# Starts of the last two expert layers: remainders on VectorE, a second bank for turned rows, filler products, one product per gate spread

### Which function is being tuned?

```python
def _L2_ffn_ref(x, w_gate, w1, w3, w2):
    logits = xt @ w_gate                                  # 8 experts
    top_logits, sel = jax.lax.top_k(logits, 2)
    probs = jax.nn.softmax(top_logits, axis=-1)
    h = silu(einsum('td,edh->eth', xt, w1)) * einsum('td,edh->eth', xt, w3)
    y = einsum('eth,ehd->etd', h, w2)
...
def _L3_ffn_ref(x, ...):
    shared_out = silu(sg) * su @ shared_down_w.T
    topk_idx, w, _ = _route(xf, router_w, correction_bias)   # 4 of 16, by groups
    combine = zeros((S, E)).at[arange(S)[:, None], topk_idx].add(w)
    h = silu(einsum('sc,ech->esh', xf, gate_w)) * einsum('sc,ech->esh', xf, up_w)
    hw = h * combine.T[:, :, None]
    routed = einsum('esh,ehc->sc', hw, down_w)
...
x = x + _L2_ffn_ref(_layernorm(x), ...)
x = x + _L3_xattn_ref(_layernorm(x), ctx_1024, ctx_1024, ...)
x = x + _L3_ffn_ref(_layernorm(x), ...)
```

### What was edited?

- In both dense layers, the remainder of the first 512 tokens is formed on DVE after the 16 normalised rows; in the last layer `w_lo` too. POOL forms the other remainders.
- Turned rows alternate between `ps_t` and a bank of `ps_y`.
- In `l2f`, ACT rounds the weights of the last four experts after the copies of the rows. In `l3f` the rounding of `spread` moves behind them.
- PE gets products whose results nobody reads: two at the end of each of the three attention stages, eight at the end of the stage before `l2f` (`mlstm`), two at the start of `l2f`, three at the start of `l3f`.
- In `l3f` the gates are turned in 48 columns, a copy in rows 0 to 15 that becomes `hi` and one in rows 32 to 47 that becomes `lo`, and one product of 48 rows spreads both. Each spread product for the next block stands ahead of the down products of its step, not behind.

```diff
@@ attention, at the end of PE's work
+                pe.wait_ge(s["sub_ready"], NT)
+                for n in range(2):
+                    nc.tensor.matmul(ps_s[:, 0, :], ident, ctxT[:, 0:512], start=True, stop=True)
@@ mlstm, at the end of PE's work
+                for done, count in ((s["root_ready"], 1), (s["scaled0"], 1), (s["scaled0"], 2), (s["scaled1"], 2)):
+                    pe.wait_ge(done, count)
+                    for n in range(2):
+                        nc.tensor.matmul(ps_g[:], ident, ctxT[:, 0:512], start=True, stop=True)
@@ both dense layers (l2f with two idle products, l3f with three)
+        turned = [ps_t[:], ps_y[:, 0, :]]
+        idle = ps_y[:, 1, :]
...
+                dve.wait_ge(s["x_hi_ready"], 1)
+                dve.wait_ge(s["xT_ready"], 1)
+                nc.vector.tensor_tensor(split.x_lo[:, 0:512], xT[:, 0:512], split.x_hi[:, 0:512], ALU.subtract
+                                        ).then_inc(s["x_lo0_ready"], 1)
...
-                    nc.scalar.copy(split.x_hi[:, r], ps_t[:]).then_inc(s["x_hi_ready"], 1)
-                    nc.scalar.copy(xT[:, r], ps_t[:]).then_inc(s["xT_ready"], 1)
+                    nc.scalar.copy(split.x_hi[:, r], turned[q % 2]).then_inc(s["x_hi_ready"], 1)
+                    nc.scalar.copy(xT[:, r], turned[q % 2]).then_inc(s["xT_ready"], 1)
...
+                for n in range(2):
+                    nc.tensor.matmul(idle, ident, g["ctxT"][:, 0:512], start=True, stop=True)
                 for q in range(4):
-                    if q >= 1:
-                        pe.wait_ge(s["xT_ready"], q)
+                    if q >= 2:
+                        pe.wait_ge(s["xT_ready"], q - 1)
                     for k in range(4):
...
-                        mm = nc.tensor.transpose(ps_t[:, P * k:P * k + P], xn[:, t, :], ident)
+                        mm = nc.tensor.transpose(turned[q % 2][:, P * k:P * k + P], xn[:, t, :], ident)
@@ top2_experts (l2f), POOL
-                for e in range(2):
-                    split_weights(e)
-                for q in range(4):
+                split_weights(0)
+                pool.wait_ge(s["x_lo0_ready"], 1)
+                split_weights(1)
+                for q in range(1, 4):
@@ grouped_experts (l3f), DVE
+                dve.wait_ge(s["w_hi_ready"], 1)
+                nc.vector.tensor_tensor(split.w_lo[:], weights[:, 0:2 * NF * P], split.w_hi[:], ALU.subtract
+                                        ).then_inc(s["w_lo_ready"], 1)
@@ grouped_experts, POOL
-                pool.wait_ge(s["w_hi_ready"], 1)
-                nc.gpsimd.tensor_tensor(split.w_lo[:], weights[:, 0:2 * NF * P], split.w_hi[:], ALU.subtract
-                                        ).then_inc(s["w_lo_ready"], 1)
-                for q in range(4):
+                nc.gpsimd.memset(gate48[:], 0.0).then_inc(s["cleared"], 1)
+                pool.wait_ge(s["w_lo_ready"], 1)
+                for q in range(1, 4):
@@ grouped_experts, the spread
-                    nc.tensor.matmul(ps_c[:, n % 2, :], rows, gate_hi[:, b, :], start=True, stop=False)
-                    nc.tensor.matmul(ps_c[:, n % 2, :], rows, gate_lo[:, b, :], start=False, stop=True
+                    nc.tensor.matmul(ps_c[:, n % 2, :], rows, gates[:, b, :], start=True, stop=True
                                      ).then_inc(s["c_ready"], 1)
...
                     for k in range(4):
+                        if b + 1 < NB:
+                            spread_gate(b + 1, k)
                         for f in range(NR):
                             mm = product(b, k, f, False, k == 3 and f == NR - 1)
-                        if b + 1 < NB:
-                            spread_gate(b + 1, k)
```

More of the change, by code:

```diff
@@ L65, in host_constants @@
             r[4 * q + e, q, 32 * e:32 * e + 32] = 1
+            r[32 + 4 * q + e, q, 32 * e:32 * e + 32] = 1
     add("spread", r)
@@ L1893, in top2_experts @@
         ps_r = ps(f"{tag}_ps_r", [P, 512])
-        names = ("xn_ready", "xT_ps_ready", "xT_ready", "x_hi_ready", "x_lo_ready", "w_hi_ready", "w_lo_ready",
+        turned = [ps_t[:], ps_y[:, 0, :]]
+        idle = ps_y[:, 1, :]
+        names = ("xn_ready", "xT_ps_ready", "xT_ready", "x_hi_ready", "x_lo0_ready", "x_lo_ready", "w_hi_ready", "w_lo_ready",
                  "logits_ready", "step", "exp_in", "exp_out", "g_ready", "u_ready", "act_ready", "h_ready",
@@ L2007, in _ @@
                 stats_on_scalar(act)
-                for e in range(4, E):
-                    round_weights(e)
                 for q in range(4):
@@ L2012, in _ @@
                     r = slice(512 * q, 512 * q + 512)
-                    nc.scalar.copy(split.x_hi[:, r], ps_t[:]).then_inc(s["x_hi_ready"], 1)
-                    nc.scalar.copy(xT[:, r], ps_t[:]).then_inc(s["xT_ready"], 1)
+                    nc.scalar.copy(split.x_hi[:, r], turned[q % 2]).then_inc(s["x_hi_ready"], 1)
+                    nc.scalar.copy(xT[:, r], turned[q % 2]).then_inc(s["xT_ready"], 1)
+                for e in range(4, E):
+                    round_weights(e)
                 def hidden(b, e):
@@ L2055, in up @@
                         pe.wait_ge(s["w_lo_ready"], e + 1)
-                        pe.wait_ge(s["x_lo_ready"], 1)
+                        pe.wait_ge(s["x_lo0_ready"], 1)
                     elif e == 0:
-                        pe.wait_ge(s["x_lo_ready"], 4)
+                        pe.wait_ge(s["x_lo_ready"], 3)
                     for f in range(NF):
@@ L2101, in grouped_experts @@
         sg = sb(f"{tag}_sg", [P, 2, 512])
-        spread = sb(f"{tag}_spread", [E, NR * P], F32R)
+        spread = sb(f"{tag}_spread", [3 * E, NR * P], F32R)
         warm = sb(f"{tag}_warm", [P, 1])
-        gate_hi = sb(f"{tag}_gate_hi", [E, NB, 512], F32R)
-        gate_lo = sb(f"{tag}_gate_lo", [E, NB, 512], F32R)
+        gates = sb(f"{tag}_gates", [3 * E, NB, 512], F32R)
+        lower = slice(2 * E, 3 * E)
         gate = sb(f"{tag}_gate", [P, NT, E])
+        gate48 = sb(f"{tag}_gate48", [P, NT, 3 * E])
         sigm, biased, first, rest, work = (sb(f"{tag}_work{i}", [P, NT, E]) for i in range(5))
@@ L2116, in grouped_experts @@
         ps_c = ps_g
-        names = ("xn_ready", "xT_ps_ready", "xT_ready", "x_hi_ready", "x_lo_ready", "w_hi_ready", "w_lo_ready",
+        turned = [ps_t[:], ps_y[:, 0, :]]
+        idle = ps_y[:, 1, :]
+        names = ("xn_ready", "xT_ps_ready", "xT_ready", "x_hi_ready", "x_lo0_ready", "x_lo_ready", "cleared", "w_hi_ready", "w_lo_ready",
                  "spread_ready", "logits_ready", "step", "exp_in", "exp_out", "gate_ready", "gateT_ps_ready",
@@ L2223, in set_gate @@
                     r.reciprocal(M[0][:], M[0][:])
-                    nc.vector.tensor_tensor(gate[:], gate[:], M[0][:].unsqueeze(2).broadcast_to(full), ALU.mult
+                    dve.wait_ge(s["cleared"], 1)
+                    twice = gate48[:].rearrange("p t (k e) -> p t k e", e=E)[:, :, 0:3:2, :]
+                    nc.vector.tensor_tensor(twice, gate[:].unsqueeze(2).broadcast_to([P, NT, 2, E]),
+                                            M[0][:].unsqueeze(2).unsqueeze(3).broadcast_to([P, NT, 2, E]), ALU.mult
                                             ).then_inc(s["gate_ready"], 1)
@@ L2265, in split_gate @@
                     dve.wait_ge(s["gate_hi_ready"], q + 1)
-                    nc.vector.tensor_tensor(gate_lo[:, q, :], ps_t[0:E, :] if q % 2 == 0 else ps_r[0:E, :],
-                                            gate_hi[:, q, :], ALU.subtract).then_inc(s["gate_lo_ready"], 1)
+                    nc.vector.tensor_tensor(gates[lower, q, :], (ps_t if q % 2 == 0 else ps_r)[lower, :],
+                                            gates[lower, q, :], ALU.subtract).then_inc(s["gate_lo_ready"], 1)
                 split_gate(0)
@@ L2304, in _ @@
                 nc.scalar.copy(split.w_hi[:], weights[:, 0:2 * NF * P]).then_inc(s["w_hi_ready"], 1)
-                nc.scalar.copy(spread[:], c("spread")[0:E, :]).then_inc(s["spread_ready"], 1)
                 for q in range(4):
@@ L2308, in _ @@
                     r = slice(512 * q, 512 * q + 512)
-                    nc.scalar.copy(split.x_hi[:, r], ps_t[:]).then_inc(s["x_hi_ready"], 1)
-                    nc.scalar.copy(xT[:, r], ps_t[:]).then_inc(s["xT_ready"], 1)
+                    nc.scalar.copy(split.x_hi[:, r], turned[q % 2]).then_inc(s["x_hi_ready"], 1)
+                    nc.scalar.copy(xT[:, r], turned[q % 2]).then_inc(s["xT_ready"], 1)
+                nc.scalar.copy(spread[:], c("spread")[0:3 * E, :]).then_inc(s["spread_ready"], 1)
                 act.wait_ge(s["exp_in"], 1)
@@ L2319, in _ @@
                     act.wait_ge(s["gateT_ps_ready"], q + 1)
-                    nc.scalar.copy(gate_hi[:, q, :], ps_t[0:E, :] if q % 2 == 0 else ps_r[0:E, :]
+                    nc.scalar.copy(gates[:, q, :], (ps_t if q % 2 == 0 else ps_r)[0:3 * E, :]
                                    ).then_inc(s["gate_hi_ready"], 1)
@@ L2331, in route @@
```

(13 more changed lines are left out.)

### What did one profiled run look like?

One profiled execution on the slowest core, in us unless ns is written; L12 is line 12 of the kernel. 1 busy time (PEld: TensorE's weight loads), 2 busy tenths in 40 slices (PEclk: granted clock), 3 DMA queues, 4 the chain that ended last, 5 costly groups with the idle time before them and its releaser, 6 DMA issues. The chain is left out here.

```text
span 932.9 us, 19599 instructions
## 1 busy us (share of the span) xinstructions
PE 796.7 (85%) x7352; PEld 637.7 (68%) x7352; DVE 550.2 (59%) x1374; ACT 410.2 (44%) x889; POOL 356.9 (38%) x404
## 2 busy tenths in 40 slices
PE   6899548977997599998469994799999979959998
PEld 3687445755775389997468652688888947748777
DVE  4687342256885854442931488665556568967942
ACT  3666412134666344434575763532222257644400
POOL 5984271656525567774010355600000066321000
PEclk9999657996998599999569997699999989967987
DMA  9900134120003112121702140000000000000000
GB/s 375 383 12 2 51 104 115 31 67 1 3 3 81 38 37 49 42 50 42 265 1 61 48 113 4 1 1 1 1 0 0 0 2 2 3 1 0 1 12 34
DMA packets 29479, 47.51 MB, mean 51 GB/s; under 512 B 5560, under 2 KB 20812, under 8 KB 28626
## 3 DMA queue, kind: packets, MB, share of 16 engines
q1 hardware_dynamic: 24096, 36.91, 11.5%
q0 software_dynamic: 4864, 8.81, 3.6%
q10 hardware_dynamic: 434, 0.63, 0.2%
HBM read 34.51 MB, written 12.73 MB: 51 GB/s over the span
## 5 line engine op out<-in xcount | busy, mean ns | idle before, releaser
L2023 ACT ACTIVATE l2f_sg<-l2f_ps_g 128x512 f32<-128x512 f32 x64 | 38.2, 599 | 102.5 <-PE l2f_ps_g L190 102.5
L2077 PEld LDWEIGHTS l2f_ps_y<-late_w,l2f_h 128*128 128x128 f32 x512 | 61.9, 192 | 2.4
L2077 PE MATMUL l2f_ps_y<-late_w,l2f_h 128*128 128x128 f32 x512 | 62.1, 275 | 0.0
L1974 DVE SCALAR_TENSOR_TENSOR x<-l2f_ps_y,l2f_gate,x 128x128 f32 (+1 forms) x128 | 37.0, 345 | 36.4 <-PE l2f_ps_y L2077 36.4
L502 POOL MEMSET l3a_vb<- 128x1152 f32 x2 | 2.1, 1096 | 145.6 <-POOLq L118 145.6
L1962 DVE TENSOR_TENSOR l2f_h<-l2f_sg,l2f_ps_u 128x512 f32<-128x512 f32 x64 | 43.6, 686 | 21.5 <-PE l2f_ps_u L190 17.2
L2797 PE MATMUL l2a_ps_k<-l2a_qz,pe_rows 128*64 128x64 f32 x512 | 39.3, 335 | 13.2 <-ACT l2a_khop L2708 8.7
L2976 POOL DMA_INDIRECT pe_rows<-in_rpe,hops x32 | 32.7, 1021 | 46.4 <-issue 27.2
L1419 POOL DMA_INDIRECT l_tokens<-y_rows,where_l x40 | 40.1, 1002 | 23.8 <-DVE y_rows L1575 12.8
L1410 POOL DMA_INDIRECT l1f_rows<-l_rows,l1f_source x40 | 41.2, 1031 | 19.0 <-issue 10.7
L1566 DVE TENSOR_TENSOR l1f_work<-l1f_sg,l1f_ps_u 128x384 f32<-128x384 f32 (+1 forms) x64 | 30.9, 486 | 27.4 <-ACT l1f_sg L1666 22.4
(11 more groups left out here) (514 smaller groups left out, 2328.7 us busy)
## 6 DMA issues: line engine op xcount, KB each, us to landing
l_weights<-in_L_experts SPq DMA_DIRECT2D x1, 6144.0 KB, 29.2
l_weights<-in_L_experts SPq DMA_DIRECT2D x1, 4096.0 KB, 14.2
late_w<-in_L_experts SPq DMA_DIRECT2D x1, 3072.0 KB, 11.2
l_tokens<-pe_rows SPq DMA_DIRECT2D x1, 2048.0 KB, 36.7
l2a_khop<-l_tokens SPq DMA_DIRECT2D x8, 256.0 KB, 4.4
l2a_work<-max_scratch SPq DMA_DIRECT2D x16, 128.0 KB, 3.0
l_slots_in<-pe_rows SPq DMA_DIRECT2D x1, 1290.0 KB, 32.4
late_w<-in_L_experts SPq DMA_DIRECT2D x1, 1152.0 KB, 13.4
```

Of the source, the lines that this page charges most:

```text
L1974: nc.vector.scalar_tensor_tensor(out=xt, in0=y, scalar=gk, in1=xt, op0=ALU.mult, op1=ALU.add).then_inc(s["x_ready"], 1)
L2023: nc.scalar.activation(sg[:, f % 2, :], ps_g[:, f % 2, :], ACT.Silu).then_inc(s["act_ready"], 1)
L2077: mm = nc.tensor.matmul(ps_y[:, e % 2, r], h[:, e % 2, f, r], w_down(e, f), start=f == 0, stop=f == NF - 1)
```

### How fast was the old version?

| | us |
|---|---|
| Median of 3 runs (range) | 926.43 (924.03 to 927.41) |
| The profiled execution's own time | 934.72 |
| Its span in the profile | 932.9 |
| PE busy | 796.7 (85%) |
| DVE busy | 550.2 (59%) |
| ACT busy | 410.2 (44%) |
| POOL busy | 356.9 (38%) |

### What did the forecast say?

The prediction said three places decide: the last layer's start, the start in the layer before, and the gate spread, where PE sets the end. Sum: 5 - 1 + 4 + 6 + 1 - 3 = 12 us, so 914 us, range 905 to 922.

### What happened to the run time?

The edit saved 1.0% of the run time.

The changed kernel takes 918.24 us (median of 15 runs, 913.50 to 924.05). The kernel before, in 15 runs beside it, takes 927.41 us (920.64 to 935.02). The ratio is 0.9897, 95% interval 0.9869 to 0.9924, so 7.0 to 12.1 us of 927.41 are gone (0.76% and 1.31% of it).

What follows compares the result with a forecast made beforehand.

Steps and rivals of the forecast that it cites:

- The gate spread: In the last expert layer, dropping 16 second products and spreading ahead of the down products together give 6 us.
- the order: Spreading ahead of the down products hides DVE's last multiplication of a block behind them: 3 times 0.5 us.
- One product: The spread loses its second product 16 times, 0.24 us each at full clock, 0.43 us at halved clock: 4.5 us.
- The clock at the end: The half-clock stretch near 900 us may shorten with PE busier: counted as 1 us.
- The last layer's start: With POOL's weight remainder on DVE behind the rows and a second bank, the first hidden product comes 5 to 6 us earlier.
- its fillers: At the last layer's start, the three filler products take back about 1 us of the gain.
- The third layer's start: In the layer before the last, two banks and a clock kept up by fillers should give 4 us.
- The fillers' price at the barriers: At the three attention ends, fillers before the barrier lose 1 to 2.5 us each, partly regained: net cost 3 us.

### Why was the prediction right, and where its sizes were off?

The direction and the size held: 914 us was forecast, in a range of 905 to 922, and 918.24 was measured, 9.2 us less than 927.41 where 12 had been forecast. Its terms were off both ways, so that the sum came close is in part luck.

**The main cause.** The gate spread (one product in place of two, ahead of the down products and not behind them) carries most of the gain. Put alone on the kernel before it made it 8.1 us faster (ratio 0.9912, 0.9877 to 0.9946), and taken out of the changed kernel it left no gain that the timing can tell (0.9996, 0.9961 to 1.0031). The prediction gave the spread 6 us of its own work. Its own work is 4.5 us: at full clock the stretch from the turn of the gates to the end takes 41.0 us with the old spread, 40.0 with the order changed alone, 37.6 with one product in place of two, and 36.5 with both. One product is the larger part (3.4 us), as forecast at 4.5; the order brings 1.0 us, forecast at 1.5. The dense starts alone, without fillers and with the old spread, made the kernel before 6.3 us faster (0.9932, 0.9890 to 0.9974); the fillers eat much of that, as said below.

**The clock at the end**, a stretch at half clock near 900 us that might shorten, was counted with 1 us, and is the term mis-sized the most. With the old spread the clock fell to 1.2 GHz for 14 to 17 us of this stretch in three of four traces, which costs 6 to 8 us each time (47.2 to 48.8 us and not 41.0); in six traces with the new spread or one half of it, it never fell there. In the three it fell within 3 us of the start of a wait of TensorE for VectorE's last multiplication of a block. That wait is not enough: with one product in the old order the wait of 0.8 us stood, and the clock stayed full, and once it did so with the old spread itself. So with the old spread the fall is likely and not certain. Its mean cost, taken as what lies between 4.5 us of work and 8.1 us timed, is an estimate of 3.6 us, about half a fall; as the 8.1 us have an interval of 5.0 to 11.4, it may lie anywhere from 0.5 to 6.9. What exactly tips the clock was not settled. The Trainium skill says, in "TensorE: Matmul & The Clock Gate", section "What's actually happening", that the half rate is the default and activity releases it, and that the number of products run at the low clock at a kernel's start differs between runs of one kernel; the traces show the like in mid-kernel, where the same instructions of this stretch meet different clocks (41.0 against 48.8 us).

**The last layer's start** was to bring 5 us less 1 us for its fillers. In the traces it brings 6.6 us (first hidden product 10.3 us behind the stage's start, 16.9 before). Taking GpSimd's weight remainder off the rows' time brings 3.1 of it (13.8 us with that alone), the second bank and the first tokens' remainder 0.7 (13.1 without fillers). So the moves alone bring 3.8 us where 5 had been forecast, and the fillers, forecast to cost 1, bring 2.8, half of it (1.4 us, 13.1 to 11.7) the three at the start and half the two ahead of the barrier. The sign of the three was wrong: they run mostly while TensorE has nothing to do, hold the first turned row up by about 0.3 us, and the turning behind them runs at full clock. That the 16 normalised rows took 9.50 us before was rightly put down to GpSimd's operation beside them: they take 4.19 us now, and 5.22 us with that one operation moved and nothing else. The Trainium skill has that rule in "SBUF — State Buffer", section "SBUF: two separate sides": VectorE and GpSimd share a port pair that one of them holds for a whole instruction while the other is blocked, VectorE where it works in a two-port mode or has two SBUF inputs. The trace agrees, one row among them taking 3.60 us beside an operation of 3.43 us; the rows lost somewhat more than its length, 4.3 us.

**The third layer's start** was to bring 4 us, from two banks and a clock kept up by the fillers, and brings 2.4 (14.8 to 12.4 us). The step that failed is the clock: full behind the fillers, it halved again during the turning, and eight routing products took 1.06 us, the next eight 1.72. Without fillers the start took 13.7 us, so the other moves bring 1.1 and the fillers 1.3. The fillers at the end of the stage before also moved the barrier by 0.6 us.

**The fillers' price at the barriers** was put at 3 us net. In the traces the gap between VectorE's last operation and the next stage grew by 2.15, 1.0 and 1.0 us at the three attention ends and by 0.6 at the fourth place, 4.8 us gross, against 2.8 us at the last layer's start and 1.3 at the third layer's. By the timings all fillers together gain nothing and tend to cost: the changed kernel without them had a ratio of 0.9852 (0.9760 to 0.9944) against 0.9897 with them, and with the old spread the starts had 0.9932 (922.33 us) without fillers and 0.9996 (925.58 us) with them, the intervals just overlapping. That is some 3 to 6 us. The parts then fit: spread and starts alone, 8.1 and 6.3 us, are 14.4, of which the whole change kept 9.2. The first attention's end is the dearest, as its fillers run at half clock (3.47 us for two), and behind it nothing is faster by as much.

**What remains open.** The terms of the traces do not add up to the timings: starts with fillers but without the new spread should be some 3 us faster than before and timed as fast. Equal executions scatter by 9 to 17 us where ten or more ran, so differences of 3 to 5 us between these variants are not certain. A part of that scatter is seen in the second attention, whose instructions are the same in the eight kernels without fillers there: from its first aggregate to that of its expert stage it took 76.2 to 81.7 us. In the slowest, the kernel before, the granted clock from 221.7 to 229.7 us was 0.50, and in the fastest, which started this stage at the same time, 0.91. Each kernel has one trace, so how often the clock falls anywhere is counted over kernels and not over executions of one.

### What carries over to other kernels?

Where a sum of high and low parts is spread or broadcast by a product with a 0/1 matrix, stack both parts as rows of one operand: one product does the work of two as long as the rows fit, 3.4 us here for 16 products. Put a small product whose result another engine works on ahead of a large group of products, not behind it, so that this work hides behind the group (1.0 us here for three block boundaries). Give TensorE filler products only where it would be idle anyway and where a paying stretch follows at once; ahead of a barrier they hold up every engine, here by 0.5 us each at full clock and 1.1 us at half.

### What did the runs show of the hardware?

- The level of TensorE's clock differs between executions of the same instruction sequence: the last stretch with the old spread took 41.0, 47.2, 48.8 and 48.8 us in four kernels that differ ahead of it, with the fall at the same block boundary each time it came.
- A clock that was full behind the fillers did not stay so through transposes and routing products with waits: in the third layer's start it fell about 4.6 us after the fillers' end, in the last layer's about 5.3 us.
- Behind six filler records that began at the halved clock and took 4.46 us, the turning ran at full clock (four transposes in 0.60 us).
- VectorE's normalised rows were slowed by a GpSimd operation beside them: 16 took 9.50 us with it and 5.22 us without, one of them 3.60 us against a median of 0.34.
